# The inverse blocks of a delta rule stored with the matrices innermost, and U by one product of 128 columns per head and group

**Profile.** One profiled execution on the slowest core, in us unless ns is written; L12 is line 12 of the kernel. 1 busy time (PEld: TensorE's weight loads), 2 busy tenths in 40 slices (PEclk: granted clock), 3 DMA queues, 4 the chain that ended last, 5 costly groups with the idle time before them and its releaser, 6 DMA issues.

```text
span 483.2 us, 11687 instructions
## 1 busy us (share of the span) xinstructions
PE 378.6 (78%) x4885; PEld 276.6 (57%) x4885; DVE 300.1 (62%) x511; ACT 254.9 (53%) x390; POOL 168.9 (35%) x185
## 2 busy tenths in 40 slices
PE   1827666889925677877879979997879999999994
PEld 1423465769824566742268868775446555565553
DVE  4495179999393488873495740237767767777411
ACT  1346869486591640026754732430565765766771
POOL 3900365970450100232042685555344253301100
PEclk9979958889965955557899987999899999999997
DMA  7950000030003002020022422322212222221000
GB/s 214 216 112 1 4 1 1 4 81 7 0 1 113 5 3 90 4 66 23 1 87 89 139 70 88 115 61 51 53 42 49 59 58 51 54 64 31 14 13 11
DMA packets 41345, 25.94 MB, mean 54 GB/s; under 512 B 20532, under 2 KB 38477, under 8 KB 41165
## 3 DMA queue, kind: packets, MB, share of 16 engines
q1 hardware_dynamic: 40165, 24.73, 18.9%
q10 hardware_dynamic: 1128, 0.47, 0.4%
HBM read 16.53 MB, written 1.05 MB: 36 GB/s over the span
## 4 chain that ended last, share of the span: by engine, by line
PE 52%; DVE 17%; ACT 15%; POOL 6%; issue 5%; DMA 2%; SPq 2%; ACTq 0%; POOLq 0%; DVEq 0%
PE ps L566 6%; PE ps L539 5%; PE ps L1780 5%; PE ps L1763 5%; PE ps L554 3%; PE ps L1621 3%; DVE arena L669 3%; PE ps L1611 2%; PE ps L509 2%; DVE arena L1407 2%; POOL arena L1010 2%; POOL arena L690 2%; PE ps L1647 2%; ACT arena L816 2%; PE ps L1669 2%
## 5 line engine op out<-in xcount | busy, mean ns | idle before, releaser
L669 DVE TENSOR_REDUCE arena<-ps 128x2 f32<-128x512 f32 x128 | 82.4, 685 | 25.1 <-PE ps L539 24.8
L610 ACT ACTIVATE arena<-ps 128x512 f32<-128x512 f32 x128 | 72.3, 600 | 29.8 <-PE ps L554 24.5
L539 PE MATMUL ps<-arena 96*128 96x256 bf16 x256 | 48.7, 277 | 6.9 <-DVE arena L669 6.4
L554 PE MATMUL ps<-arena 99*128 99x256 bf16 x256 | 47.7, 273 | 0.9 <-DMA arena<-arena 0.6
L539 PEld LDWEIGHTS ps<-arena 96*128 96x128 bf16 x256 | 19.4, 98 | 28.2 <-DVE arena L669 19.6
L566 PE MATMUL ps<-arena 128*9 128x256 f32 x512 | 33.7, 380 | 1.4 <-ACT arena L610 1.1
L1054 POOL TENSOR_SCALAR arena<-arena,gall 128x512 f32<-128x512 f32 x10 | 18.7, 1874 | 44.0 <-DMA arena<-in_experts 44.0
L1295 DVE TENSOR_TENSOR hT<-arena 128x62 f32<-128x62 f32 (+15 forms) x31 | 27.8, 898 | 1.1
L554 PEld LDWEIGHTS ps<-arena 99*128 99x128 bf16 x256 | 24.2, 98 | 6.9 <-ACT arena L610 2.8
L1297 DVE TENSOR_TENSOR arena<-arena,hT 128x62 f32<-128x62 f32 (+15 forms) x31 | 24.1, 776 | 1.1
L1763 PE MATMUL ps<-xnT,arena 128*128 128x256 f32 x80 | 22.7, 409 | 1.8 <-POOL arena L1054 1.2
(11 more groups left out here) (319 smaller groups left out, 921.9 us busy)
## 6 DMA issues: line engine op xcount, KB each, us to landing
arena<-arena SPq DMA_DIRECT2D x192, 32.0 KB
arena<-in_experts SPq DMA_DIRECT2D x10, 514.0 KB, 3.9
arena<-in_frev SPq DMA_DIRECT2D x16, 256.0 KB, 4.8
we<-in_experts SPq DMA_DIRECT2D x6, 514.0 KB, 4.1
X<-in_x SPq DMA_DIRECT2D x2, 512.0 KB, 5.3
arena<-arena SPq DMA_DIRECT2D x16, 64.0 KB, 2.0
y<-in_x SPq DMA_DIRECT2D x1, 1024.0 KB, 6.4
out_dram<-k_sl SPq DMA_DIRECT2D x8, 128.0 KB, 1.9
```

The costliest lines, as they stand in the source:

```text
L539: ins = pe.matmul(ps_first[:, u % 2, L * t:L * t + L], KT[0:PAD_ROWS, b % 3, h, P * t:P * t + P], QT[0:PAD_ROWS, b % 3, h, :], start=True, ...
L554: ins = pe.matmul(ps_scores[:, u % 3, L * t:L * t + L], KT[0:PAD_ROWS + MROWS, b % 3, h, P * t:P * t + P], QT[0:PAD_ROWS + MROWS, b % 3, h ...
L610: act.activation(E1[:, u % 8].rearrange("p t q -> p (t q)"), ps_scores[:, u % 3, :], ACT.Exp, scale=DS ** -0.5).then_inc(l1_exp_done, 1)
L669: dve.reduce_max(row_max[:, b % 2, :, h], ps_first[:, u % 2, :].rearrange("p (t k) -> p t k", t=2), axis=AX.X).then_inc(l1_max_done, 1)
```

**Old kernel.**

| | before |
|---|---|
| measured, median of 3 | 485.13 us |
| profiled execution, its own time | 484.93 us |
| its span | 483.2 us |
| PE busy | 378.6 us (78%), 4885 matmuls |
| DVE busy | 300.1 us (62%) |
| ACT busy | 254.9 us (53%) |
| POOL busy | 168.9 us (35%) |
| share of the chain that ended last | PE 52%, DVE 17%, ACT 15%, POOL 6%, issue 5% |

**Computes.**

```python
A = jnp.where(strict_lower, jnp.einsum('bhncd,bhnsd->bhncs', k_beta, k), 0.0)
attn_inv = solve_triangular(eye + A, broadcast_to(eye, A.shape), lower=True)
u = attn_inv @ v
w = attn_inv @ k_beta
def step(S, inp):
    attn_local = jnp.where(incl_lower, q_i @ jnp.swapaxes(k_i, -1, -2), 0.0)
    u_t = u_i - w_i @ S
    o_i = q_i @ S + attn_local @ u_t
    return (S + jnp.swapaxes(k_i, -1, -2) @ u_t, o_i)
...
x = x + delta_attention(xn) + mixture_of_experts(xn)
x = x + attention(layernorm(x)) + ternary_product(layernorm(x))
```

**Patch.** GT_blocks goes from (matrix, column) to (column, matrix) order: the 64 matrices are innermost. The two copies then write runs of 64 neighbouring words, and one column of a matrix lies 64 words from the next. U is made with one product for each head and group, whose weights are all 128 columns of the block-diagonal matrix, in place of four products of 32. The products for W keep their number and shape, and read the matrix as the moving operand with the new stride.

```diff
-        GT_blocks = carve([H * NG, P], start=used[0] - words_of(A64, A_prob, Sbd, G, AT))
+        GT_blocks = carve([P, H * NG], start=used[0] - words_of(A64, A_prob, Sbd, G, AT))
...
-                ins = copy(GT_blocks[C * q:C * q + C, :, C * q + 16 * r:C * q + 16 * r + 16].rearrange("p x c -> p c x"), src)
+                ins = copy(GT_blocks[C * q:C * q + C, C * q + 16 * r:C * q + 16 * r + 16, :], src)
...
-            gt_words = GT_blocks[:].rearrange("p x c -> p (x c)")
+            gt_words = GT_blocks[:].rearrange("p c x -> p (c x)")
...
-                    for q in range(Q4):
-                        ins = pe.matmul(PA[C * q:C * q + C, g // 4, P * (g % 4) + DH * h:P * (g % 4) + DH * h + DH],
-                                        GT_blocks[:, NG * h + g, C * q:C * q + C], vb_sl[:, g, hs], start=True, stop=True)
+                    ins = pe.matmul(PA[:, g // 4, P * (g % 4) + DH * h:P * (g % 4) + DH * h + DH],
+                                    GT_blocks[:, :, NG * h + g], vb_sl[:, g, hs], start=True, stop=True)
...
                     ins = pe.matmul(PB[hs, g // 4, P * (g % 4):P * (g % 4) + P], kb_sl[:, g, hs],
-                                GT_blocks[:, NG * h + g, :], start=True, stop=True)
+                                    GT_blocks[:, :, NG * h + g], start=True, stop=True)
```

**Effect.** New time over old: 1.0244, so slower.

The changed kernel takes 499.65 us (median of 4 runs, 495.39 to 505.86) against 484.89 us (median of 4) for the kernel before. It is slower, by 14.8 us at the medians, where 476.5 us was forecast. The ratio of 1.0244, 95% interval 1.0182 to 1.0306, is of the fast runs alone, without the changed kernel's slow run of 505.86 us, so it is smaller than the 1.030 of the medians. The interval lies wholly above 1, but leaves open whether the loss is more or less than 2%.

What follows compares the result with a forecast made beforehand. The serial chain from the inverses' copies through U and W was taken to bound the kernel: 3.5 + 4.6 + 0.8 = 8.9 us saved, trimmed for expert transfers, so 485.1 - 8.6 = 476.5 us, range 472 to 482.

Steps and rivals of the forecast that it cites:

- That only this stretch would matter, and that what it loses reaches the end: From the copies of the inverses to the end of the W products: a serial chain, its savings reaching the end almost whole.
- The copies, 3.5 us saved: ScalarE's four copies of the inverses: without the 512-byte write stride, 7.60 us falls to 4.1, 3.5 saved.
- U in about 9 us, 4.6 saved: U products: 128 at 0.075 us each at the low clock, about 9 us in place of 13.6, 4.6 saved.
- The clock comes up under denser work: U products: dense work might raise the clock from 0.50 of 2.4 GHz, costing less than 0.075 us each near the end.
- Instruction supply: U products: 512 small ones idle 5.8 us of 13.6 for issue; with 128 the supply keeps up.
- W in about 5 us, 0.8 saved: W products: 4.7 us busy plus 1.1 idle becomes about 5, without the gap and with some extra for the strided moving operand.
- The way to slower, 502 us, with a chance of 0.04: Reads at 256-byte stride cost twice as much: U 30.2 us, W 3.8 more, total 502; chance of slower 0.04.

**Why the prediction was wrong.**

The main cause first. A pair below is one weight load and one matmul as the profile records them; each float32 product is recorded as two. U was made with four products of 32 weight columns, each into its own quarter of the array's columns, and is now made with one product of 128. At the lower clock the old pairs followed each other about every 15 ns, so four took 61 ns. One pair with 128 weight columns takes 215 to 219 ns at the same clock. U went from 13.7 us, issue gaps of 5.8 included, to 28.0 us. With the new product alone, in the old layout, the kernel took 501.32 us against 488.06 (ratio 1.0314) and U 27.5 us; with the new layout alone it took 488.85 us (ratio 0.9995). The loss is the product's.

That the four small products overlapped inside the array is the reading that fits these times: each of the old loads lasted 156 ns by its record, with the next one beginning about 15 ns later. No run took the strips away and left the size of the products. The scan of the kernel before bears on it, with products of 32 rows, 32 weight columns and 32 moving columns, all at a clock of 0.50. Those of L1682 change their row strip from one product to the next, those of L1690 go four in a row to the same tile of the array:

```profile
L1647 PEld LDWEIGHTS ps<-arena 128*32 128x32 f32 x512 | 7.3, 156 | 14.2 <-ACT arena L816 8.0 <-issue 6.2
...
171.20 0.83 PE L1682 MATMUL ps<-arena,k_sl 32*32 32x32 f32 x60
...
171.87 2.24 PE L1690 MATMUL ps<-arena 32*32 32x32 f32 x63
```

The first kind takes 14 ns a pair, the second 36 ns. The second also reads other operands and adds to what stands in PSUM, so this supports the reading without proving it.

- **That only this stretch would matter, and that what it loses reaches the end.** Right. The stretch from the copies of the inverses to the copies of W grew by 12.4 us and the whole kernel by 14.8. Of the rest, 0.7 came ahead of it and 1.7 net behind it, where two windows had a granted clock of 0.76 in place of 1.00.
- **The copies, 3.5 us saved.** Right: ScalarE's four went from 7.60 to 4.04 us when their writes became contiguous.
- **U in about 9 us, 4.6 saved.** This is the step that failed: U took 28.0 us, 14.3 more than before. The price was 0.075 us for a pair with 128 weight columns at the low clock, and a pair took 0.219 us. The price was taken from two groups of transposes, 0.118 and 0.069 us each. The 0.069 us was measured at a clock of 1.00 and the 0.118 us at 0.50, so 0.075 us was a price of the high clock. And transposes are a poor measure for a float32 product: with each product on the same strided tile replaced by a transpose of 32 rows, U took 9.3 us, 64 records of 146 ns in place of 128 of 219. Halving the rows of the product changed nothing (28.0 us).
- **The clock comes up under denser work.** It did not. The profile shows TensorE busy through all of U, and the granted clock at 0.50 until about 171 us, well into W. With 128 moving columns in place of 32, and nothing else changed, it was 0.50 until 141 us and 1.00 from 142 us on. With the clock up, U was still no shorter (28.3 us).
- **Instruction supply.** Right, and beside the point: the 5.8 us of issue gaps in U are gone, but what replaced them costs more.
- **W in about 5 us, 0.8 saved.** Wrong by 2 us: 7.1 us, against 5.5 before. The extra for the stride of 256 bytes in the moving operand was set too small. With the stride, W's matmuls took 7.19 us in the changed kernel, where most of W ran at a clock of 0.50, and 7.17 us with 128 moving columns in U, where all of W ran at 1.00. With neighbouring columns they took 3.70 us at 1.00, and 6.28 us with the new product alone in the old layout, at 0.50 until near their end.
- **The way to slower, 502 us, with a chance of 0.04.** It named strided reads for U at 128 x 0.236 us and came near the time for another reason, which is luck: with neighbouring columns U is just as slow at the lower clock (27.5 us). The stride's doubling is real, but shows only with the clock up: with 128 moving columns U took 28.3 us with the stride and 17.2 us without it.

The kernel before had a better row to price U by: the second products of the main expert (L1621), which are float32 products with 128 weight columns. Its group, a window that they fill from 126 us on, and the window that holds the transposes of 0.069 us:

```profile
L1621 PE MATMUL ps<-wm,arena 128*128 128x128 f32 x128 | 15.7, 276 | 1.3 <-ACT arena L1161 1.3
...
126.00:130.00 4.00, 3.46 (x30) 3.20 (x28) 0.00 (x0) 2.33 (x7) 4.00 (x2) 1.00 0.00 0
...
44.00:48.00 4.00, 3.64 (x31) 2.60 (x30) 1.93 (x4) 1.01 (x1) 0.00 (x0) 1.00 0.02 4
```

A pair took 3.46/30 = 115 ns there at a clock of 1.00. An estimate from it is 128 x 0.115 = 14.7 us for U with the clock up, already more than the 13.7 us of before, and twice that, 29 us, at the clock of 0.50 that U had.

The Trainium skill bears on both costs. "TensorEngine Tiling (Array Packing)", section "Key Properties", says that different tiles of the array can load weights and multiply in parallel; the 15 ns spacing of the old U agrees. "Advanced Engine Details and Errata", section "SBUF Cachelines", says that accesses which each fall into another 16-byte line pay a penalty; W's 7.17 against 3.70 us at the same clock agrees with it.

What stays open: whether the strips alone account for the 61 against 215 ns, since no run separates them from the size of the product; why the transposes took 146 ns, when those of the kernel before with half the stride, 64 rows and 64 moving columns took 118; and whether the lower clock behind the scan has to do with the change.

**What to carry to other kernels.**

Small products that fill separate column strips of the array can follow each other much faster than one wide product takes: here 61 ns for four with 32 weight columns against 215 ns for one with 128. Merging four into one block-diagonal product saved issue gaps of 5.8 us and still lost 14.3 us. Price a float32 product by a float32 product at the same granted clock, never by a transpose. A layout that makes a copy's writes contiguous moves the stride to the products' reads: with the layout alone, 3.6 us were saved on the copies and 3.8 us lost in W.

**What the runs showed of the hardware that was not expected.**

- A pair with 128 float32 weight columns took 215 ns at clock 0.50 and about 105 ns (38 in 4 us) at 1.00 with neighbouring columns, but about 220 ns at both with 256 bytes between them.
- W's 128 pairs, whose moving operand has the same 256 bytes between its columns, took 7.17 to 7.19 us at both levels of the clock, against 3.70 us at 1.00 with neighbouring columns.
- For 28 us of U, with TensorE busy 100% of the time by the records, the granted clock stayed at 0.50. In the two runs with four times the moving columns it stood at 1.00 from 142 us (U began at 136.7) and from 148 us (U began at 141.6).
- A float32 product is recorded as two pairs, a float32 transpose as one.
- ScalarE's copy of 1024 float32 words out of PSUM took 1.90 us with 512 bytes between the words written, and 1.01 us contiguous; VectorE's four copies went from 7.65 to 4.91 us.
